# Three adjacency layers as (adj x W) in another order, and biases as products, in a graph network with experts on one Trainium2 core

### What is the reference?

```python
# stage 2: eight dense experts, weighted by a thresholded gate
ex_out = einsum('td,edf->etf', x, W_exp) + b_exp[:, None, :]
results = einsum('etf,te->tf', ex_out, weights)

# stage 3: three graph layers
def _gcn_layer(x, adj, W, b):
    support = einsum('bnf,fh->bnh', x, W)
    return einsum('bnm,bmh->bnh', adj, support) + b
x = relu(_gcn_layer(batch_graph, adj, W1, b1))
x = relu(_gcn_layer(x, adj, W2, b2))
out = _gcn_layer(x, adj, W3, b3)
```

### Which lines change?

The adjacency is applied first, to rows that are not turned, which gives the turned operand of the product with W. b1 and b2 enter that product's sum through a product of a matrix with rows of ones and a matrix that holds the bias's high and low half in rows 0 and 32. The gate weights are laid out three times in a 128x128 tile and turned; ScalarE copies the turned tile as a high half, VectorE puts the low half in rows 32 to 39, and one fp32r product with the stacked high, high and low halves of the expert biases replaces the fp32 product. The orders of the steps change on TensorE, ScalarE, VectorE and GpSimd. Some clearing of tiles and halving of biases is added ahead of the loop.

```diff
 # ScalarE
-            def relu(l, g):
-                for dst in (hid_hi[l], hid[l]):
-                    for c in range(KD):
-                        last = nc.scalar.activation(dst[:, c * P:(c + 1) * P], bank[7][:, c * P:(c + 1) * P],
-                                                    ACT.Relu, bias=b12[:, l * KD + c:l * KD + c + 1])
+            def hi_agg(l, g, keep=True):
+                act.wait_ge(sem(f"agg{l}_done"), g.n + 1)
+                wait_from(act, sem(f"sup{l}_done"), g.n)
+                high = nc.scalar.copy(aT_hi[l][:, :], bank[7][:, 0:D])
+                if not keep:
+                    high.then_inc(sem("aT0_hi"), 1)
+                else:
+                    wait_from(act, sem(f"aT{l}_split"), g.n)
+                    nc.scalar.copy(aT[l][:, :], bank[7][:, 0:D]).then_inc(sem(f"aT{l}_kept"), 1)
+            def relu(l, g):
+                act.wait_ge(sem(f"sup{l}_done"), g.n + 1)
+                wait_from(act, sem(f"agg{l + 1}_done"), g.n)
+                nc.scalar.activation(hid[l][:, :], bank[6][:, 0:D], ACT.Relu).then_inc(sem(f"hid{l}_ready"), 1)
...
 # VectorE
+            def low_agg(g):
+                dve.wait_ge(sem("aT0_hi"), g.n + 1)
+                nc.vector.tensor_tensor(aT_lo[0][:, :], bank[7][:, 0:D], aT_hi[0][:, :].bitcast(F32),
+                                        ALU.subtract).then_inc(sem("aT0_split"), 1)
+            def low_gw(g):
+                rows = slice(QUAD, QUAD + E)
+                dve.wait_ge(sem("gwT_hi"), g.n + 1)
+                nc.vector.tensor_tensor(gwT[rows, :], bank[2][rows, P:2 * P], gwT[rows, :].bitcast(F32),
+                                        ALU.subtract).then_inc(sem("gwT_split"), 1)
...
             def step(g, nxt=True, nx2=True, b1=True, b2=True):
                 one, two, new = g.plus(-1), g.plus(-2), g.plus(1)
+                low_gw(g)
                 if nxt:
                     norm_a(new)
-                combine(g, 0)
                 if b1:
                     norm_b(one)
+                combine(g, 0)
+                combine(g, 1)
                 if nxt:
                     low_a(new)
                 if b1:
-                    low_b(one)
-                combine(g, 1)
+                    low_agg(one)
                 combine(g, 2)
...
 # TensorE
             def bias(g):
-                pe.wait_ge(sem("gwT_kept"), g.n + 1)
-                nc.tensor.matmul(bank[2][:, D:2 * D], gwT[:, :], bexp[:, :], start=True, stop=True).then_inc(
+                pe.wait_ge(sem("gwT_split"), g.n + 1)
+                nc.tensor.matmul(bank[2][:, D:2 * D], gwT[:, :], bexp3[:, :], start=True, stop=True).then_inc(
                     sem("bexp_done"), 1)
+            def aggregate(l, g):
+                if l == 0:
+                    pe.wait_ge(sem("d_normed"), g.n + 1)
...
+                else:
+                    pe.wait_ge(sem("hid1_ready"), g.n + 1)
+                    nxt = g.n + 2
+                    pe.wait_ge(sem("aT0_split"), min(nxt, B) if isinstance(nxt, int) else nxt)
+                src = xn[1] if l == 0 else hid[l - 1]
+                for c in range(KD):
+                    last = nc.tensor.matmul(bank[7][:, c * P:(c + 1) * P], src[:, c * P:(c + 1) * P],
+                                            adjTs[g.par][:, :], start=True, stop=True)
             def support(l, g):
+                pe.wait_ge(sem(f"aT{l}_split"), g.n + 1)
...
+                if l < 2:
+                    nc.tensor.matmul(bank[6][:, 0:D], ones_rows[:, :], brow[:, l * D:(l + 1) * D], start=True,
+                                     stop=False)
...
 # TensorE's step, from the second expert chunk on
                 experts(g, 1, 0)
-                if b2:
-                    aggregate(1, two)
+                experts(g, 1, 1)
                 if nxt:
                     turn_a(new)
-                experts(g, 1, 1)
                 if b1:
-                    turn_b(one)
+                    aggregate(0, one)
                 experts(g, 2, 0)
+                if b2:
+                    aggregate(2, two)
                 experts(g, 2, 1)
+                if nxt:
+                    gate(new)
                 if b1:
                     support(0, one)
-                if nxt:
-                    gate(new)
                 experts(g, 3, 0)
-                if b1:
-                    aggregate(0, one)
                 if b2:
                     support(2, two)
+                if b1:
+                    aggregate(1, one)
                 experts(g, 3, 1)
                 if nxt:
                     experts(new, 0, 0)
-                if b2:
-                    last_sum(two)
```

More of the change, by code:

```diff
@@ L36 @@
 EXPERT_BANK = (3, 4, 5, 4)
+QUAD = 32
 class Graph:
@@ L138, in build @@
         gate_bias = sb("gate_bias", [P, E + 1])
-        bexp = sb("bexp", [E, D])
-        b12 = sb("b12", [P, 2 * KD])
+        bexp_raw = sb("bexp_raw", [P, D])
+        bexp_hi = sb("bexp_hi", [P, D], F32R)
+        bexp3 = sb("bexp3", [P, D], F32R)
+        brow_raw = sb("brow_raw", [P, 2 * D])
+        brow_hi = sb("brow_hi", [P, 2 * D], F32R)
+        brow = sb("brow", [P, 2 * D], F32R)
+        ones_rows = sb("ones_rows", [P, P], F32R)
         b3_all = sb("b3_all", [P, D])
@@ L181, in build @@
         bias_sb = sb("bias_sb", [P, D])
-        sup = [sb(f"sup{i}", [P, D]) for i in range(3)]
+        aT_hi = [sb(f"aT_hi{i}", [P, D], F32R) for i in range(3)]
+        aT_lo = [sb(f"aT_lo{i}", [P, D], F32R) for i in range(3)]
+        aT = [None] + [sb(f"aT{i}", [P, D]) for i in (1, 2)]
         hid = [sb(f"hid{i}", [P, D]) for i in range(2)]
@@ L210, in build @@
         gri = sb("gri", [P, 1])
-        gw = [sb(f"gw{i}", [P, E]) for i in range(2)]
-        gwT = sb("gwT", [E, P])
+        gw = [sb(f"gw{i}", [P, P]) for i in range(2)]
+        gwT = sb("gwT", [P, P], F32R)
         adjTs = [sb(f"adjTs{i}", [P, P]) for i in range(2)]
-        hid_hi = [sb(f"hid_hi{i}", [P, D], F32R) for i in range(2)]
-        hid_lo = [sb(f"hid_lo{i}", [P, D], F32R) for i in range(2)]
         sx = sb("sx", [P, D])
@@ L269, in build @@
                      for i in range(2)] for last, at in W2_AT.items()}
+        gw3 = [t[:, 0:3 * QUAD].rearrange("p (r c) -> p r c", c=QUAD)[:, :, 0:E] for t in gw]
         oh3 = onehot[:, :].rearrange("p (e g) -> p e g", e=ME)
@@ L359, in _ @@
                              w.rearrange("(k p) n -> p k n", p=P)).then_inc(sem("gnn_in"), 16)
-            sp.wait_ge(sem("gate_zeroed"), 1)
+            sp.wait_ge(sem("consts_set"), 1)
             gr = gate_raw[:, :].rearrange("p (k n) -> p k n", k=KD)
@@ L366, in _ @@
             sp.dma_start(gate_bias[:, E:E + 1], b_thr.partition_broadcast(P)).then_inc(sem("gate_in"), 16)
-            sp.dma_start(bexp[:, :], b_exp).then_inc(sem("bias_in"), 16)
-            sp.dma_start(b3_all[:, :], b3.partition_broadcast(P)).then_inc(sem("bias_in"), 16)
+            for q in range(3):
+                sp.dma_start(bexp_raw[q * QUAD:q * QUAD + E, :], b_exp).then_inc(sem("bias_in"), 16)
             for l, b in enumerate((b1, b2)):
-                sp.dma_start(b12[:, l * KD:(l + 1) * KD], b.rearrange("(k p) -> p k", p=P),
-                             allow_slow_non_contiguous=True).then_inc(sem("bias_in"), 16)
+                for q in range(2):
+                    sp.dma_start(brow_raw[q * QUAD:q * QUAD + 1, l * D:(l + 1) * D],
+                                 b.partition_broadcast(1)).then_inc(sem("bias_in"), 16)
+            sp.dma_start(b3_all[:, :], b3.partition_broadcast(P)).then_inc(sem("b3_in"), 16)
             wv = wraw[:, :].rearrange("p (k e n) -> p k e n", k=KD, e=E)
@@ L381, in load_and_zero @@
                 sp.dma_start(xg[bass.ds((g.n - 2) * P, P), :], zeros[:, :]).then_inc(sem("slots_zeroed"), 16)
-            sp.wait_ge(sem("zeroed"), 1)
+            sp.wait_ge(sem("consts_set"), 3)
             zeroed_by = 2 + TILES * HALVES
@@ L492, in _ @@
         def _(pool):
[L493 to L499, removed]
+            nc.gpsimd.memset(gate_raw[:, :], 0.0).then_inc(sem("consts_set"), 1)
+            nc.gpsimd.memset(minus_half[:, :], -0.5).then_inc(sem("consts_set"), 1)
+            nc.gpsimd.memset(zeros[:, :], 0.0).then_inc(sem("consts_set"), 1)
+            nc.gpsimd.memset(gad[:, E:E + 1], TINY).then_inc(sem("consts_set"), 1)
+            nc.gpsimd.memset(ones[:, :], 1.0).then_inc(sem("consts_set"), 1)
+            nc.gpsimd.memset(ident[:, :], 0.0).then_inc(sem("consts_set"), 1)
+            pool.wait_ge(sem("consts_set"), 6)
             nc.gpsimd.affine_select(out=ident[:, :], in_=ident[:, :], compare_op=ALU.not_equal, fill=1.0,
                                     base=0, pattern=[[-1, P]], channel_multiplier=1).then_inc(sem("ident_set"), 1)
-            pool.wait_ge(sem("ones_set"), 1)
+            pool.wait_ge(sem("consts_set"), 5)
             nc.gpsimd.affine_select(out=below[:, :], in_=ones[:, :], compare_op=ALU.is_gt, fill=0.0,
@@ L509, in _ @@
                 sem("iotas_set"), 1)
```

(151 more changed lines are left out.)

23 lines of the change are left out of this document (4 added, 19 removed).

### Where does the old version spend its time?

How to read it: one execution, slowest core, us unless ns; L and a number is a source line. 1 busy time by engine, 2 the same in 40 slices (tenths; PEclk the granted TensorE clock), 3 DMA queues, 4 the chain that set the end, 5 groups by cost and what they waited for, 6 DMA issues and landing times.

```text
span 1272.2 us, 28343 instructions
## 1 busy us (share of the span) xinstructions
PE 1143.3 (90%) x7059; PEld 967.2 (76%) x7059; DVE 942.3 (74%) x2610; ACT 632.2 (50%) x1857; POOL 634.6 (50%) x960
## 2 busy tenths in 40 slices
PE   3999979999999999999999999999699888999820
PEld 2667756888888888888888888887689888999820
DVE  5777756777777777777777777776587898888712
ACT  2666643555555555555555555555455555555400
POOL 2443322444434555555555554433467576666645
PEclk7999998999999999999999999999799999999965
DMA  6444310000000111111111110002266566666535
GB/s 160 125 128 144 109 57 12 26 25 24 21 21 25 41 45 41 41 45 37 45 41 45 41 45 25 21 24 88 92 181 222 179 203 202 196 186 204 162 112 161
DMA packets 103676, 114.61 MB, mean 90 GB/s; under 512 B 13592, under 2 KB 94944, under 8 KB 103648
## 3 DMA queue, kind: packets, MB, share of 16 engines
q1 hardware_dynamic: 99808, 103.80, 26.3%
q0 software_dynamic: 3840, 10.49, 2.7%
HBM read 87.51 MB, written 26.74 MB: 90 GB/s over the span
## 4 chain that ended last, share of the span: by engine, by line
PE 66%; DVE 11%; POOL 9%; issue 9%; DMA 2%; ACT 1%; DVEq 1%; POOLq 0%; SPq 0%; ACTq 0%
PE bank L86 17%; PE bank L87 15%; PE bank L88 15%; POOL h_lo L623 5%; PE bank L1412 5%; DVE wsplit L1192 3%; PE bank L1381 3%; PE bank L1420 2%; DVE wsplit L1200 2%; PE bank L1306 2%; POOL rstd L323 1%; POOL fy L652 1%; DVE h_hi L1209 1%; PE bank L1335 1%; PE bank L1292 1%
## 5 line engine op out<-in xcount | busy, mean ns | idle before, releaser
L542 POOL TENSOR_TENSOR hid_lo<-hid,hid_hi 128x256 fp32r<-128x256 f32 x128 | 94.1, 735 | 266.1 <-ACT hid L763 264.2
L86 PE MATMUL bank<-wsplit,xT_lo 128*128 128x512 f32 x512 | 224.0, 437 | 0.0
L87 PE MATMUL bank<-wsplit,xT_hi 128*128 128x512 f32 x512 | 202.7, 396 | 0.0
L88 PE MATMUL bank<-wsplit,xT_hi 128*128 128x512 f32 x512 | 202.3, 395 | 0.0
L623 POOL TENSOR_TENSOR h_lo<-hf,h_hi 128x512 fp32r<-128x512 f32 x92 | 161.9, 1789 | 72.1 <-DVE h_hi L1209 72.1
L86 PE MATMUL bank<-mT_hi,wsplit 128*128 128x256 f32 x368 | 107.9, 293 | 23.1 <-DVE wsplit L1192 21.3
L88 PEld LDWEIGHTS bank<-wsplit,xT_hi 128*128 128x128 f32 x512 | 97.0, 189 | 21.7
L86 PE MATMUL bank<-wsplit,h_lo 128*128 128x256 f32 x368 | 105.7, 287 | 7.6 <-DVE wsplit L1200 7.6
L754 ACT COPY sup<-bank 128x256 f32<-128x256 f32 x192 | 72.5, 378 | 77.3 <-PE bank L88 77.3
L86 PEld LDWEIGHTS bank<-wsplit,xT_lo 128*128 128x128 f32 x512 | 97.5, 190 | 14.9 <-issue 0.7
L87 PE MATMUL bank<-mT_lo,wsplit 128*128 128x256 f32 x368 | 105.5, 287 | 0.0
(11 more groups left out here) (187 smaller groups left out, 3389.7 us busy)
## 6 DMA issues: line engine op xcount, KB each, us to landing
wraw<-in_L_ffn_w_dram SPq DMA_DIRECT2D x46, 1024.0 KB, 5.7
xa<-in_x_dram SPq DMA_DIRECT2D x64, 128.0 KB, 2.1
xin<-in_x_dram SPq DMA_DIRECT2D x64, 128.0 KB, 2.1
out_dram<-xo SPq DMA_DIRECT2D x64, 128.0 KB, 1.7
routed_x<-zeros SPq DMA_DIRECT2D x46, 128.0 KB, 1.8
mx<-routed_x SPq DMA_DIRECT2D x23, 256.0 KB, 2.7
routed_y<-my SPq DMA_DIRECT2D x23, 256.0 KB, 5.8
adjin<-in_adj_dram SPq DMA_DIRECT2D x64, 64.0 KB, 1.8
```

The lines of the kernel that those rows point to most:

```text
L86: pe.matmul(out, lhs_lo, rhs_hi, start=first, stop=False)
L87: pe.matmul(out, lhs_hi, rhs_lo, start=False, stop=False)
L88: return pe.matmul(out, lhs_hi, rhs_hi, start=False, stop=last)
L542: nc.gpsimd.tensor_tensor(hid_lo[l][:, :], hid[l][:, :], hid_hi[l][:, :].bitcast(F32), ALU.subtract).then_inc(sem(f"hid{l}_split"), 1)
```

### How fast was the old version?

| | |
|---|---|
| median of 3 runs | 1274.11 us (1271.91 to 1274.39) |
| span of the profiled execution | 1272.2 us (its own device time is not listed apart from the three runs) |
| mean granted TensorE clock | 0.955 |
| busy TensorE, VectorE, ScalarE, GpSimd | 90%, 74%, 50%, 50% |

### What happened to the run time?

Run time went up by 12.6%.

The changed kernel takes 1434.4 us (median of four runs, 1433.48 to 1434.9) against 1274.25 us for the kernel before. The ratio is 1.1262, with a 95% interval of 1.1246 to 1.1278: 160 us slower.

The account below looks back on a forecast made before the run. TensorE was taken as full in the loop over 64 graphs; two new stalls on VectorE (1.5 and 0.6 us) less 0.5 us saved gave 1.6 us a graph, about 103 us, so 1378 us, range 1320 to 1430.

Parts of the forecast that it names:

- The wait at the bias product: TensorE's expert-bias product waits for VectorE's low half behind about 3.1 us of queue, against 1.5 us of work: stall about 1.5 us.
- The wait of the third aggregation: It reuses the first aggregation's bank and waits for its low half on VectorE: 2.0 us against 1.4, stall 0.6 us.
- The step that failed: Sum per graph in the loop: 2.1 us of stalls less 0.5 us saved, 1.6 us more, about 103 us over 64 graphs.
- the saving on TensorE: Transposes gone, bias product 0.62 to about 0.12 us, one type switch fewer, ones products add 0.24: about 0.5 us a graph saved.
- The way to the other side: VectorE's slack lets it run ahead so neither wait ends last; only the saving stays, 1242 us; chance of faster 0.08.
- The forecast of a lower granted clock: The stalls in the loop may also lower TensorE's granted clock, widening the range upward; no separate size given.

Follow-up runs that it names:

- the kernel with all four moves: Changed kernel with low half behind last combination, first aggregation in bank 1, first rectification ahead of gate's exponentials, finish ahead of last combination: 1302.4 us.
- The kernel of 1364.1 us: Changed kernel with low half right behind last combination, first aggregation in bank 1, first rectification ahead of gate's exponentials: 1364.1 us, ratio 1.0725 to the kernel before.

### Why the prediction had the direction and two of three waits, and fell short in size

The forecast was 1378 us, range 1320 to 1430, with 0.90 for slower; 1434.4 us was measured. Slower was right; the time lies just above the range.

**The main cause.** TensorE waits, once a step, for what VectorE makes at the end of its own step. Two results stand there. One is the low half of the turned gate weights, which the new bias product needs. The other is the final sum of a graph (finish in the code), which VectorE must read out of PSUM bank 6 before the next graph's second layer is written there. In the changed kernel the wait for the low half shows as 1.53 us a step in the profile, and as 1.7 us of 2.9 us of gaps a step when read from the starts of TensorE's products. Moving the low half ahead of the merge of VectorE's two sums, the statistics and the final sum changed nothing (1435.4 us), since the final sum then held TensorE for 1.35 us at the next product. Two other waits took the rest of the gaps; with them out of the way too, the kernel took 1364.1 us. Moving the final sum forward as well brought that down to 1302.4 us. Putting the low half back behind merge and statistics brought it up to 1385.6 us, of which about 17 us are a lower clock in twelve steps. So each of the two results alone still holds the loop. Four moves that leave TensorE's products as they are win back 132 of the 160 us.

**The wait at the bias product.** Forecast: VectorE's last combination, the merge, the statistics and the final sum come first, so TensorE stalls about 1.5 us (3.1 us to the low half less 1.5 us of work, which is rather 1.6). Measured: 1.53 us by the profile's waits, 1.7 us by the spacing of products. This step held. The Trainium skill, PSUM — Partial Sum Buffer, section "Engine vs sequencer instructions", states that VectorE's queue is strictly first in, first out. The trace agrees: the turned weights' high half was ready at 500.73 us and the low half began at 502.33 us, behind the final sum, which began at 501.88.

What the forecast missed is that this wait was not alone at its place. The next product is the first into bank 6, and its wait for the final sum was given no price, though it was in the full diff (a semaphore of the final sum where ScalarE's copy had been). With the old bias product put back and only the layers changed it shows as 0.62 us a step, beside two other waits of 0.45 us, and that kernel is 136 us slower than the kernel before.

**The wait of the third aggregation.** Forecast 0.6 us, measured 0.6 us by spacing and 0.45 us by the waits. It held in size. The stated reason, a combination ahead of two subtractions on VectorE, was not tested apart, but the trace has it so: VectorE goes from the combination at 505.43 us to the low half at 506.55 us without idling, and TensorE starts at 507.11. Counted from the start of the first aggregation (505.35) both terms were smaller than forecast, 1.76 us against 1.15 us of TensorE's work instead of 2.0 against 1.4, and their difference is the same.

**The step that failed** is the sum of the waits, in "Together a graph costs 2.1 - 0.5 = 1.6 us more". A graph cost about 2.55 us more, and the largest part of the difference is a wait that had no term in the sum. The third product with W writes bank 6 and waits until ScalarE has rectified the first layer out of it, and the rectification stands behind the gate's exponentials; 0.6 us by spacing, 0.45 us by the waits. Besides, the first wait was 0.2 us longer. And the saving on TensorE was about 0.35 us, not 0.5: TensorE's own work in a step went from about 10.8 to 10.5 us. The bias product took 0.22 us from its start to that of the next product, not 0.12 (0.62 before), and the expert product behind the removed transposes still starts slowly, where a plain fp32 aggregation now stands ahead of it. With these sizes 2.9 - 0.35 is 2.55 us a step, 161 us.

**The way to the other side**, that VectorE runs ahead and only the saving stays, did not happen: VectorE's combinations waited for TensorE for 204.3 us in all, and TensorE for VectorE in every step. An engine that is 67% busy was late at two of TensorE's three waits, and the third was for ScalarE at 39%.

**The forecast of a lower granted clock** did not come true in the changed kernel, which kept 1.00 throughout the loop from 300 us on.

What stays open: the kernel with all four moves is still 28 us above the kernel before, with about 10.5 us of TensorE's own work in steps of 11.2 to 11.5 us. Read by the spacing of products, TensorE still waits there about 0.4 us a step for normed rows, 0.15 us for the low half of the gate weights and 0.1 us, on average, for a low half from GpSimd. That is nearly all of the 0.8 us, and 0.8 us less the 0.35 us saved is the 28 us. No run took these waits away. How the 70 us between 1434.4 and 1364.1 us divide between the first aggregation's own bank and the earlier rectification was not run apart either.

### What carries over to other kernels?

When a change moves a result to another engine's queue or another PSUM bank, write down for every product all the semaphores it waits for, and price each by where the instruction that posts it stands in that engine's order, not by its engine's busy share. Two waits that end at nearly the same place hide each other: removing the one that the profile names can bring nothing, and the next one shows only then. In this kernel an instruction that hands back a bank paid off when it stood ahead, in idle time, instead of last: moving one of 0.42 us won 62 us.

### What did the runs show of the hardware?

A fall of TensorE's granted clock came with the order of one small instruction. Two kernels with the final sum moved forward differ only in whether VectorE makes the low half of the gate weights right behind the last combination (1302.4 us) or first in its next step (1385.6 us). The first kept a granted clock of 1.00 from 225 to 900 us. In the second, TensorE's last product before a gap was issued at 470.39 us, and the bias product followed at 472.69 us. The step after that gap ran partly at the lower level (columns: stretch, TensorE busy and count, granted clock, DMA share, GB/s):

```profile
472.70:476.00 3.30, 3.30 (x14) 0.66 0.00 0
476.00:479.00 3.00, 3.00 (x17) 0.80 0.14 44
479.00:482.00 3.00, 3.00 (x22) 1.00 0.00 0
```

That step took 13.80 us (472.69 to 486.49), the next two 12.50 and 12.22 us, so the fall cost about 1.4 us. It came back every fourth or sixth step, 51 or 75 us apart, twelve times in the loop, and the mean clock from 300 to 950 us was 0.97. The changed kernel kept 1.00 from 300 to 1050 us, with TensorE less busy (164.0 us of 200 against 172.8) but its idle time in three shorter gaps a step. The kernel of 1364.1 us, whose idle time is in the main one wait of 1.46 us a step, kept 1.00 from 225 to 975 us. The Trainium skill, TensorE: Matmul & The Clock Gate, section "Part 1: The HAM clock gate", knows only the levels of 1.2 and 2.4 GHz; by it, the means of 0.66 and 0.80 are mixtures of both in their stretches, which the products of this run agree with (0.63 us instead of 0.39 to 0.48 for one of 512 columns at 473.81 us).
